# Squares of a feature interaction laid out by chunk, and the first layer moved into the middle of the step before

**Profile.** The page is one execution under the profiler, slowest core; times in us unless marked ns, Lnnn a source line. Parts: engine busy times, 40 slices in busy tenths (PEclk is TensorE's granted clock), DMA queues, the critical chain, the costliest instruction groups (busy, mean ns, idle before and its releaser), DMA issues.

```text
span 1257.6 us, 14606 instructions
## 1 busy us (share of the span) xinstructions
PE 1130.5 (90%) x5376; PEld 418.3 (33%) x5376; DVE 1131.7 (90%) x572; ACT 696.6 (55%) x1221; POOL 951.8 (76%) x619
## 2 busy tenths in 40 slices
PE   0078799999999999999999999998999899998997
PEld 0023233333333333333333333333333333333234
DVE  0089799998999999999999999998999999998793
ACT  0046464755557464665566475565647565575561
POOL 7767988888887987888878788788878888736400
PEclk9999899999999999999999999999999999999998
DMA  3445426163543617254463606355281635436000
GB/s 90 144 184 187 139 85 225 29 214 104 168 160 114 211 29 236 67 186 139 130 195 86 226 18 213 112 168 158 72 248 28 211 98 185 141 118 201 1 1 1
DMA packets 64902, 167.36 MB, mean 133 GB/s; under 512 B 14304, under 2 KB 23280, under 8 KB 64832
## 3 DMA queue, kind: packets, MB, share of 16 engines
q1 hardware_dynamic: 48416, 162.20, 35.8%
q0 software_dynamic: 16384, 4.23, 6.0%
q10 hardware_dynamic: 32, 0.01, 0.0%
HBM read 157.98 MB, written 8.40 MB: 132 GB/s over the span
## 4 chain that ended last, share of the span: by engine, by line
PE 33%; DVE 29%; issue 13%; POOL 10%; ACT 6%; DMA 2%; SPq 1%; ACTq 0%; DVEq 0%; POOLq 0%
DVE z L587 27%; PE acc L383 24%; PE acc L355 5%; POOL zp L271 4%; POOL zp L283 3%; POOL looked_up L255 3%; ACT xk L479 3%; PE stage L404 2%; ACT xk_pool L487 1%; DVE zvec L597 1%; DMA x_scratch<-x_t 1%; PE acc L361 1%; ACT zs L495 1%; ACT zcross L506 0%; DMA rep<-x_scratch 0%
## 5 line engine op out<-in xcount | busy, mean ns | idle before, releaser
L587 DVE TENSOR_TENSOR z<-x_b,xk 128x2048 f32<-128x2048 f32 x471 | 1040.8, 2275 | 39.7 <-PE acc L383 39.6
L383 PE MATMUL acc<-z,w_cin 128*64 128x512 f32 x3768 | 905.3, 596 | 42.6 <-POOL zp L283 33.1
L255 POOL DMA_INDIRECT looked_up<-tbl,idx x512 | 491.5, 960 | 148.9 <-issue 142.7
L383 PEld LDWEIGHTS acc<-z,w_cin 128*64 128x64 f32 x3768 | 293.6, 137 | 621.8 <-issue 574.9
L473 ACT ACTIVATE xk<-acc 64x512 f32<-64x512 f32 x256 | 145.9, 570 | 356.0 <-DVE z L587 184.7
L479 ACT ACTIVATE xk<-acc 32x512 f32<-32x512 f32 x512 | 288.8, 564 | 95.5 <-DVE z L587 88.7
L271 POOL TENSOR_TENSOR zp<-x_b,rep 128x2048 f32<-128x2048 f32 x60 | 272.7, 4569 | 64.8 <-issue 47.4
L283 POOL TENSOR_TENSOR zp<-x_b,xk_pool 128x2048 f32<-128x2048 f32 x41 | 187.3, 4569 | 61.4 <-issue 29.4
L383 PE MATMUL acc<-zp,w_cin 128*64 128x512 f32 x328 | 157.4, 625 | 0.0
L495 ACT ACTIVATE zs<-acc 128x512 f32<-128x512 f32 x96 | 104.4, 1125 | 40.2 <-PE acc L383 31.8
L355 PE MATMUL acc<-zp,w_s 128*64 128x512 f32 x480 | 109.5, 598 | 0.0
(11 more groups left out here) (23 smaller groups left out, 197.2 us busy)
## 6 DMA issues: line engine op xcount, KB each, us to landing
x_b<-x_scratch SPq DMA_DIRECT2D x256, 512.0 KB, 6.5
rep<-x_scratch SPq DMA_DIRECT2D x32, 512.0 KB, 4.7
looked_up<-tbl,idx POOLq DMA_INDIRECT x512
x_scratch<-x_t SPq DMA_DIRECT2D x32, 256.0 KB, 2.3
w_cin<-w SPq DMA_DIRECT2D x2, 512.0 KB, 4.8
wt_s<-wt SPq DMA_DIRECT2D x1, 512.0 KB, 6.2
wt_s<-wt SPq DMA_DIRECT2D x1, 256.0 KB, 5.7
mlp_in<-dense_t SPq DMA_DIRECT2D x16, 8.0 KB, 9.2
```

What stands on the lines that cost most here:

```text
L255: pool.indirect_dma_start(out=looked_up[:, g % 2, m * D:(m + 1) * D], out_offset=None, in_=tables[m], in_offset=bass.IndirectOffsetOnAxis( ...
L383: last = nc.tensor.matmul(to[H * c:H * (c + 1)], w_cin[:, layer - 1, k], block_at((s, j, c))[:, u], start=(k == 0), stop=(k == KT - 1))
L587: nc.vector.tensor_tensor(block_at((s, j, c)), x0_b[:, at, :, c], xk[:, 2 * arr + c].unsqueeze(1).to_broadcast([P, T, N]), ALU.mult,).then ...
```

**Old kernel.**

- median of three runs: 1260.39 us
- the profiled execution: its time, its span: 1259.34 us, 1257.6 us
- TensorE (PE) matmuls busy: 1130.5 us (90%)
- VectorE (DVE) busy: 1131.7 us (90%)
- GpSimd (POOL) busy: 951.8 us (76%)
- ScalarE (ACT) busy: 696.6 us (55%)
- L587, VectorE's blocks: count, mean, idle before them for PE L383: 471, 2275 ns, 39.6 us
- L383, TensorE waiting for GpSimd's blocks of L283: 33.1 us
- L361, matmuls of the squares: records, busy: 128, 33.0 us
- granted TensorE clock, mean: 0.985

**Computes.**

```python
e = jnp.stack([tbl_0[ids[:, 0]], ..., tbl_31[ids[:, 31]]], axis=1)     # (2048, 32, 16)
x0 = e; xk = x0; outs = []
for W in (W0, W1, W2):                    # (32, 32, 64), (32, 64, 64), (32, 64, 64)
    xk = relu(einsum('bmd,bhd,mhk->bkd', x0, xk, W))
    outs.append(sum(xk, axis=2))
h = concatenate([outs..., dense_ctx], axis=1)                          # (2048, 208)
h = maximum(h @ W_top1 + b_top1, 0.0); h = maximum(h @ W_top2 + b_top2, 0.0)
y = h @ W_top3
```

**Modification.** The squares tile, which was one Square of the staged transpose, is now loaded from the scratch copy of x0 in DRAM with one chunk in each 32 partitions, and squared in place by ScalarE. Its four matmuls (two chunks by two pairs) take 64 rows of weights instead of 128 and stand together ahead of pair 0's first-layer blocks. The first layer of the next group's pair 0 is moved from ahead of the fourth step to between its second and third round; since the squares write both pairs' accumulators, it waits for `taken` 6(g-1)+5. ScalarE does `take(g, 2, 0)` ahead of `xk_tiles(4g+4)`. Waits on the squares are replaced by waits on `x0_in_sbuf` where the staging accumulator is reused.

```diff
@@ -64,7 +64,7 @@
         zp = sb("zp", [P, PR, T, N])
         w0_s = sb("w0_s", [P, T, H])
         w0_t = z[:, 0, 0, 0:T * H].rearrange("p (t k) -> p t k", t=T)
-        w_sq = sb("w_sq", [P, CHUNKS, H])
+        w_sq = sb("w_sq", [P, 2, H])
         w_cin = sb("w_cin", [P, 2, KT, H])
         wt1_s = sb("wt1_s", [P, 2, F1])
         wt2_s = sb("wt2_s", [P, F1 // P, F2])
@@ -92,6 +92,7 @@
         rows_looked_up = [sem(f"rows_looked_up{i}") for i in range(2)]
         x0_transposed = sem("x0_transposed")
         x0_in_sbuf = sem("x0_in_sbuf")
+        x0_by_chunk = sem("x0_by_chunk")
         sq_ready = sem("sq_ready")
         x0_stored = sem("x0_stored")
         rep_loaded = [sem(f"rep_loaded{p}") for p in range(PAIRS)]
@@ -99,7 +100,7 @@
         z_ready = sem("z_ready")
         zp_ready = sem("zp_ready")
         blocks_used = sem("blocks_used")
-        l0_done = sem("l0_done")
+        squares_used = sem("squares_used")
         xk_ready = sem("xk_ready")
         xk_pool_ready = sem("xk_pool_ready")
         taken = sem("taken")
@@ -144,9 +145,9 @@
             used[0, p, "l0"] = len(used) + 1
         for g in range(G):
             for s in range(4):
-                if s == 3 and g + 1 < G:
-                    used[g + 1, 0, "l0"] = len(used) + 1
                 for j in range(4):
+                    if (s, j) == (3, 2) and g + 1 < G:
+                        used[g + 1, 0, "l0"] = len(used) + 1
                     used[4 * g + s, j] = len(used) + 1
             if g + 1 < G:
                 used[g + 1, 1, "l0"] = len(used) + 1
@@ -213,6 +214,7 @@
                 sp.wait_ge(x0_in_sbuf, g + 1)
                 if g >= 2:
 
+                    sp.wait_ge(x0_by_chunk, DMA * (g - 1))
                     for p in range(PAIRS):
                         sp.wait_ge(rep_loaded[p], DMA * (g - 1))
                         for i in range(2):
@@ -222,6 +224,12 @@
                 sp.wait_ge(x0_stored, 2 * DMA * (g + 1))
                 load_rep(g, 0)
                 load_half(g, 0, 0)
+                if g > 0:
+                    sp.wait_ge(squares_used, g)
+
+                first = x0_dram[g % 2, 0]
+                src = bass.AP(first.tensor, first.offset, [[N, CHUNKS], [ROW, M], [1, N]])
+                sp.dma_start(sq[:], src).then_inc(x0_by_chunk, DMA)
                 load_rep(g, 1)
                 if g == 0:
                     load_half(g, 1, 0)
@@ -323,7 +331,7 @@
             def transposes(g):
                 pe.wait_ge(rows_looked_up[g % 2], M * DMA * (g // 2 + 1))
                 if g >= 1:
-                    pe.wait_ge(sq_ready, g)
+                    pe.wait_ge(x0_in_sbuf, g)
                 if g >= 3:
                     pe.wait_ge(y_ready, g - 2)
                 by_coord = looked_up[:, g % 2].rearrange("p (mc q) -> p q mc", q=DC)
@@ -345,22 +353,27 @@
                     pe.wait_ge(xk_ready, 4 * (4 * g - 1) + 4)
                     if 4 * g - 1 in POOL_STEPS:
                         pe.wait_ge(xk_pool_ready, pool_copy(4 * g - 1))
-                    pe.wait_ge(taken, 6 * (g - 1) + 4)
-                elif g > 0:
 
                     pe.wait_ge(taken, 6 * (g - 1) + 5)
+                if p == 0:
+                    squares(g)
                 blocks_ready((g, p, "l0", 0), (g, p, "l0", 1))
                 for t in range(T):
                     for c in range(2):
                         last = nc.tensor.matmul(
                             to[H * c:H * (c + 1)], w0_s[:, t], block_at((g, p, "l0", c))[:, t],
-                            start=(t == 0), stop=False)
+                            start=False, stop=(t == T - 1))
                 last.then_inc(blocks_used, 1)
+
+            def squares(g):
+
                 pe.wait_ge(sq_ready, g + 1)
                 for c in range(2):
-                    last = nc.tensor.matmul(
-                        to[H * c:H * (c + 1)], w_sq[:, 2 * p + c], sq[:], start=False, stop=True)
-                last.then_inc(l0_done, 1)
+                    for p in range(PAIRS):
+                        rows = slice(H * p, H * (p + 1))
+                        last = nc.tensor.matmul(
+                            acc[H * c:H * (c + 1), BANK[0][p]], w_sq[rows, c], sq[rows], start=True, stop=False)
+                last.then_inc(squares_used, 1)
 
             def contract(s):
                 g, layer, p = s // 4, 1 + s % 4 // 2, s % 2
@@ -376,6 +389,8 @@
                         pe.wait_ge(xk_pool_ready, pool_copy(s - 1))
                     pe.wait_ge(taken, 6 * g + s % 4)
                 for j in range(4):
+                    if (s % 4, j) == (3, 2) and g + 1 < G:
+                        layer0(g + 1, 0)
                     blocks_ready((s, j, 0), (s, j, 1))
                     for u in range(T):
                         k = T * j + u
@@ -388,7 +403,7 @@
             def mlp1(g):
                 pe.wait_ge(mlp_in_ready, g + 1)
                 pe.wait_ge(dense_loaded[g % 2], DMA * (g // 2 + 1))
-                pe.wait_ge(sq_ready, min(g + 3, G))
+                pe.wait_ge(x0_in_sbuf, min(g + 3, G))
                 for i in range(F1 // P):
                     cols = slice(i * P, (i + 1) * P)
                     nc.tensor.matmul(stage[:, cols], wt1_s[:, 0, cols], mlp_in[:, 0], start=True, stop=False)
@@ -422,8 +437,6 @@
                 contract(4 * g + 2)
                 if g > 0:
                     mlp2(g - 1)
-                if g + 1 < G:
-                    layer0(g + 1, 0)
                 contract(4 * g + 3)
                 if g > 0:
                     mlp3(g - 1)
@@ -450,9 +463,10 @@
                 if g > 0:
                     act.wait_ge(x0_stored, 2 * DMA * g)
                 nc.scalar.activation(x0_t[:], stage[:], ACT.Copy).then_inc(x0_in_sbuf, 1)
-                if g > 0:
-                    act.wait_ge(l0_done, 2 * g)
-                nc.scalar.activation(sq[:], stage[:], ACT.Square).then_inc(sq_ready, 1)
+
+            def square(g):
+                act.wait_ge(x0_by_chunk, DMA * (g + 1))
+                nc.scalar.activation(sq[:], sq[:], ACT.Square).then_inc(sq_ready, 1)
 
             def slot_free(s, arr, c):
 
@@ -463,7 +477,7 @@
             def xk_tiles(s):
                 g, layer, p = s // 4, s % 4 // 2, s % 2
                 if layer == 0:
-                    act.wait_ge(l0_done, 2 * g + p + 1)
+                    act.wait_ge(blocks_used, used[g, p, "l0"])
                 else:
                     act.wait_ge(blocks_used, used[s - 2, 3])
                 src = acc[:, BANK[layer][p]]
@@ -544,17 +558,20 @@
                     x0_out(g + 1)
                 xk_tiles(4 * g + 2)
                 take(g, 1, 0)
+                if g + 1 < G:
+                    square(g + 1)
                 xk_tiles(4 * g + 3)
                 take(g, 1, 1)
                 if g > 0:
                     h1_out(g - 1)
+                take(g, 2, 0)
                 if g + 1 < G:
                     xk_tiles(4 * g + 4)
-                take(g, 2, 0)
                 if g > 0:
                     h2_out(g - 1)
 
             x0_out(0)
+            square(0)
             act.wait_ge(weights_loaded, WEIGHTS)
             xk_tiles(0)
             for g in range(G):
@@ -660,8 +677,8 @@
 
     twice = ((m - other) % M == M // 2)[:, :, None]
     row = np.arange(P)
-    square = row // CHUNKS
-    of_chunk = (row % CHUNKS)[:, None] == np.arange(CHUNKS)
+    square = row % M
+    of_chunk = (row // M % 2)[:, None] == np.arange(2)
 
     def tiles(w):
         p, k = np.meshgrid(np.arange(P), np.arange(KT), indexing="ij")
```

**Outcome.** Slower: a run takes 6.1% more time than it did.

The time came out on the side that was forecast, and far outside the range. The kernel after has a median of 1343.54 us over four runs (1323.98 to 1357.79), the kernel before 1260.81 us beside it. The ratio is 1.0608, with a 95% interval of 1.0556 to 1.066, so the change costs about 77 us. The medians lie 83 us apart; the ratio, which the text goes by, is of fast runs alone and leaves out the longest of the four (1357.79 us), which is the profiled one, at a mean granted TensorE clock of 0.952 against 0.957 to 0.966, so its sums run somewhat above the others'.

The account below looks back on a forecast made before the run. VectorE, GpSimd and TensorE were taken as nearly equally loaded. 1260 us plus near 20 us of GpSimd waiting minus about 10 us of TensorE work gave 1270 us; the forecast was 1269 us, range 1244 to 1290 us.

Parts of the forecast that it names:

- its sum (1260 + 20 - 10): Whole kernel: 1260 us before, plus near 20 us of GpSimd loss, minus about 10 us of TensorE work saved, 1270 us.
- TensorE was to save 0.86 us a group on the squares: Squares' matmuls: overlapping 64-row tiles halve twice 0.86 us a group, 13.8 us over 16 groups, about 10 us counting.
- GpSimd was to wait 7.0 us longer for a slot in an even group: GpSimd's three-slot ring, pair 1's first block: about 7.0 us new idle time, 49 us over seven even groups.
- The step that it reaches the end with some 20 us: GpSimd's ring wait, partly absorbed by slack: net loss 2 to 4 us per two groups, near 20 us in all.
- ScalarE was to get the first layer's result 7 us later: At the moved first layer of pair 0, ScalarE receives its result 7 us later.
- VectorE perhaps to lose some 3 us more when TensorE lags: At the moved first layer, VectorE may lose some 3 us more when TensorE lags.
- The way to the other side: Whole kernel: slack absorbs GpSimd's wait, shorter squares come through whole, about 1248 us; faster by over 0.5% had chance 0.28.

**Why the prediction was wrong.**

The change cost 77 us, and the main cause is a wait that the prediction did not have, and for which its sum (1260 + 20 - 10) has no term: TensorE's third MLP layer stands between the fourth step and pair 1's first layer and needs h2, the output of the second MLP layer, and ScalarE made h2 (`h2_out`) behind its copies of xk for the next group. Those copies start when pair 0's first layer ends. Before, a whole step of matmuls (13.73 us) followed, and the copies and h2 fitted under it; the third layer's matmuls waited 0.7 us for ScalarE in the whole run. With the first layer in the middle of the step only 7.0 us of matmuls are left over 10.1 us of ScalarE's work, so TensorE stands 3.26 us in each of 13 groups, 42 us, and mostly runs slower behind it: the first-layer matmuls were busy 131.8 us instead of 109.5 (125.2 us in the kernel with the move alone). With nothing but h2_out put ahead of the copies, the changed kernel fell from 1343.54 to 1291.92 us (ratio 1.0608 to 1.0251), some 45 of the 77 us, and the kernel with the move alone from 1335.35 to 1275.34 us (1.0602 to 1.0135); the third layer's matmuls again waited 0.7 us in both. With ScalarE's order left as it was and three rounds of matmuls behind the moved first layer instead of two, the move alone took 1280.49 us. The Trainium skill, "PSUM — Partial Sum Buffer", section "Engine vs sequencer instructions", says that "ScalarE/VectorE/GpSimdE queues are strict FIFO"; the trace agrees: in the group read, h2_out starts 0.03 us after the last copy, although TensorE's second layer, its input, had ended 21 us earlier.

Point by point:

- TensorE was to save 0.86 us a group on the squares, 13.8 us over 16 groups, of which 10 us come through. The work did go: the squares' 128 records were busy 33.0 us before and 18.3 us after, and a group's four tiles took 1.02 us instead of 1.72, 0.70 us less. The time did not follow. With h2_out first and the first layer moved, the ratio is 1.0135 with the old squares and 1.0251 with the new ones, so their part cost some 15 us with its saving in it. With the squares alone laid out by chunk, each pair's two tiles by themselves, the kernel took 1278.02 us, 16 us more than before. The sum had no term for the longer way of the squares over DRAM, and put down 10 us of gain where this part cost time.
- GpSimd was to wait 7.0 us longer for a slot in an even group, 49 us in all, of which near 20 us reach the end. The wait came as forecast and was even larger: 9.44 us in the group read, 105.4 us in all against 13.6. The step that it reaches the end with some 20 us was not borne out: with this wait filled by look-ups, in the changed kernel with h2_out put first, the time went from 1291.92 to 1288.26 us, and the intervals overlap. What late blocks of GpSimd cost TensorE is not in that, as TensorE waited 14.8 us for them instead of 14.6.
- ScalarE was to get the first layer's result 7 us later, and VectorE perhaps to lose some 3 us more when TensorE lags. VectorE waited 6.99 us for xk in the group read and 59.8 us in all. The prediction looked at one of the two things that ScalarE makes at that spot, xk for VectorE, and not at what TensorE needs from behind it. That is the step that failed, and h2's 3.26 us in 13 groups stand in its place: it asked who uses the moved result, and not what stands in ScalarE's queue behind that use.
- The way to the other side was 1248 us, with GpSimd's wait absorbed and the shorter squares coming through whole. No run came near. Every kernel with either part of the change was slower than before, the fastest with a ratio of 1.0130.

What stays open: with h2 first, the move alone still costs 1.35%, about 17 us. Its trace shows two waits at the spot in even groups, TensorE 1 to 2 us for pair 1's blocks and VectorE some 5 us for xk; they were not told apart. VectorE idles 61.8 us in all ahead of its blocks there, 39.7 us before. Nor was it tried by itself why the squares' load costs 16 us: with it the loads of `rep`, which GpSimd's first-layer blocks read, take 8.5 to 9.8 us to land (median) instead of 4.6 to 4.8. And every run with the move has `take(g, 2, 0)` ahead of the copies too; in the group read it was done 12 us before they began.

**What to carry to other kernels.**

When a piece of work is moved later in one engine's queue, take every engine that starts on its result and write down what stands behind that start in its queue: all of it moves later too, also what has nothing to do with the moved piece. Compare the length of that tail (12.0 us before, 10.1 after) with the work left to the engine that needs its end (13.73 us before, 7.0 after); a slack that changes sign turns into a wait in every iteration. Exchanging two calls in the tail's engine gave back 45 to 59 us here, where filling a 9.2 us wait of GpSimd in every second group gave back 4 to 5, which is not clear of the noise.

**What the runs showed of the hardware.**

A wait of TensorE of about 3 us cost more than itself. The windows of the kernel after around the 3.26 us wait (us, busy us of PE, PEld, DVE, ACT and POOL, granted clock, DMA share, GB/s):

```profile
624.00:631.00 7.00, 7.00 (x34) 2.16 (x30) 5.46 (x3) 6.53 (x12) 6.56 (x2) 1.00 0.00 0
634.30:641.40 7.10, 7.02 (x22) 2.24 (x24) 7.10 (x5) 1.02 (x2) 5.27 (x7) 0.59 0.07 6
642.00:655.00 13.00, 13.00 (x62) 4.07 (x58) 10.19 (x6) 11.83 (x21) 10.99 (x9) 1.00 0.06 4
```

TensorE ran at the full clock (2.4 GHz), stood 3.26 us, ran mostly at the lower level (1.2 GHz), and came back. The 16 first-layer records took 5.98 us instead of 3.58, so the wait cost 5.7 us. It was not the same each time: of the 13 waits of 3.26 us in the profile with the move alone, three were followed by matmuls at full speed, and behind the other ten the first-layer matmuls took 4.8 to 6.0 us on the timeline instead of 3.65. Shorter waits could do it too: in the changed kernel with h2_out first they took 5.35 us behind one of 2.00 us, at a granted clock of 0.68, and 3.65 us behind four others of 2.0 us. The wait of 3.92 us in the kernel with the squares alone was followed by 6 us at half speed:

```profile
281.50:287.50 6.00, 5.94 (x14) 1.94 (x16) 6.00 (x4) 0.00 (x0) 4.71 (x5) 0.50 0.74 238
```

That idle gaps of TensorE in the middle of a kernel can lower its clock is stated in the Trainium skill, "TensorE: Matmul & The Clock Gate", section "HAM oscillation — how this bites in real kernels"; these windows agree.

The 64-row tiles of the two pairs ran side by side: eight records of the squares took 1.02 us on the chain, where twice four of 128 rows took 0.86 us each. One pair's two tiles by themselves saved nothing: in the kernel with the squares alone four records took 1.01 us, and the 128 records were busy 35.3 us.
